# Fp8 feed-forward: the token stream quantised in three portions, the last token tile rounded and brought down in two halves

**Profile.** How to read it: one execution, slowest core, us unless ns; L and a number is a source line. 1 busy time by engine, 2 the same in 40 slices (tenths; PEclk the granted TensorE clock), 3 DMA queues, 4 the chain that set the end, 5 groups by cost and what they waited for, 6 DMA issues and landing times. The chain is left out here.

```text
span 2466.7 us, 41802 instructions
## 1 busy us (share of the span) xinstructions
PE 2311.0 (94%) x14312; PEld 1599.2 (65%) x14312; DVE 1766.8 (72%) x2886; ACT 977.2 (40%) x1356; POOL 1453.9 (59%) x830
## 2 busy tenths in 40 slices
PE   6989999999899998999999999997779799999995
PEld 5645555556799987655555578996467555555563
DVE  7876777773499998677777536984888567777726
ACT  3214444443333333444444423332421344444426
POOL 3547888886055553488888903551200088898850
PEclk8999999999799999999999989998889899999997
DMA  7563444341644333434445154431110434535300
GB/s 260 202 192 84 100 103 115 87 112 47 205 125 110 113 110 92 97 94 114 104 98 118 34 180 102 124 105 34 56 61 1 100 88 97 119 90 117 89 26 16
DMA packets 113736, 254.14 MB, mean 103 GB/s; under 512 B 45398, under 2 KB 68806, under 8 KB 112288
## 3 DMA queue, kind: packets, MB, share of 16 engines
q1 hardware_dynamic: 113632, 252.76, 38.8%
HBM read 227.59 MB, written 24.35 MB: 102 GB/s over the span
## 5 line engine op out<-in xcount | busy, mean ns | idle before, releaser
L1192 DVE TENSOR_REDUCE at_mx<-at_pm 112x1 f32<-112x500 f32 x1128 | 706.4, 668 | 268.0 <-PE at_pm L984 267.1
L958 POOL TENSOR_TENSOR at_pp<-at_p 125x896 f32<-125x896 f32 x288 | 632.7, 2198 | 155.9 <-ACT at_p L1168 155.8
L1168 ACT ACTIVATE at_p<-at_sc 125x896 f32<-125x896 f32 x576 | 497.8, 916 | 572.2 <-PE at_sc L1018 572.0
L1029 PE MATMUL at_cx<-at_p,keys_v 125*64 125x448 f32 x2304 | 495.7, 551 | 0.0
L965 POOL TENSOR_TENSOR at_pp<-at_pp 125x896 f32<-125x896 f32 x192 | 405.9, 2114 | 11.5
L1029 PEld LDWEIGHTS at_cx<-at_p,keys_v 125*64 125x64 f32 x2304 | 140.2, 136 | 209.2 <-issue 170.0
L984 PE MATMUL at_pm<-keys_kr,at_qr 64*112 64x500 f32 x1128 | 267.4, 443 | 7.5 <-DVE at_mx L1192 6.4
L2046 POOL TENSOR_TENSOR ex_al<-ex_a,ex_ah 128x896 fp32r<-128x896 f32 x64 | 137.6, 2150 | 221.5 <-ACT ex_ah L2019 221.5
L984 PEld LDWEIGHTS at_pm<-keys_kr,at_qr 64*112 64x112 f32 x1128 | 132.0, 171 | 190.0 <-DVE at_mx L1192 140.1
L1009 PE MATMUL at_sc<-at_qh,keys_kh 64*125 64x448 f32 x1152 | 220.5, 370 | 2.8 <-POOL at_ql L943 2.8
L1018 PE MATMUL at_sc<-at_shift,at_pick 64*125 64x448 f32 x1152 | 217.9, 366 | 0.0
(11 more groups left out here) (331 smaller groups left out, 3763.2 us busy)
## 6 DMA issues: line engine op xcount, KB each, us to landing
keys_kh<-keys_turned_high SPq DMA_DIRECT2D x96, 375.0 KB, 5.2
keys_kl<-keys_turned_low SPq DMA_DIRECT2D x96, 375.0 KB, 7.3
keys_kr<-keys_turned_high SPq DMA_DIRECT2D x94, 375.0 KB, 8.6
keys_v<-keys_roped SPq DMA_DIRECT2D x48, 375.0 KB
ex_cx<-choice SPq DMA_DIRECT2D x32, 336.0 KB, 4.9
ex_cx<-choice SPq DMA_DIRECT2D x32, 224.0 KB, 4.4
ex_cx<-choice SPq DMA_DIRECT2D x16, 448.0 KB, 4.5
w_f<-in_Wg SPq DMA_DIRECT2D x32, 192.0 KB, 2.9
```

Of the source, the lines that this page charges most:

```text
L958: nc.gpsimd.tensor_tensor(pp[:, slot, :, :], p[:, 2 * i % SLOTS, :, :], p[:, (2 * i + 1) % SLOTS, :, :], ALU.add).then_inc(paired.sem, 1)
L1029: last = nc.tensor.matmul(cx[64 * z:64 * z + 64, 0, 0:W], v[:, u, c, :], p[:, c % SLOTS, z, :], start=c == 0, stop=c == KC - 1)
L1168: nc.scalar.activation(p[:, c % SLOTS, :, :], sc[0:KP, c % 2, :, 0:W], ACT.Exp).then_inc(exped.sem, 1)
L1192: nc.vector.tensor_reduce(mx3[:, u, at:at + 1], pm[0:PW, m % 2, 0:MW], AX.X, ALU.max).then_inc(maxread.sem, 1)
```

**Timings so far.**

| what | us |
|---|---|
| measured, median of 3 (lowest to highest) | 2485.07 (2473.19 to 2487.82) |
| the profiled execution: its time, its span | 2468.7, 2466.7 |
| busy over the span: PE, DVE | 2311.0 (94%), 1766.8 (72%) |
| first quantising instruction of the stream, to the last addition of this stage | 1818.10 to 1928.56 |
| one DVE TENSOR_TENSOR of the rounding, 128x256, 128x1024, 128x1536 | 0.42, 1.22, 1.76 |
| one TENSOR_REDUCE of it, the same three widths | 0.41, 1.21, 1.74 |
| from 1840 to 1850: PE busy, DVE busy, granted clock | 8.63, 8.50, 0.73 |
| from 1870 to 1880: the same | 9.28, 8.80, 1.00 |
| from 1910 to 1920: the same | 4.81, 8.80, 0.85 |

**Reference program.**

```python
def _mx_dequant(t):                  # blocks of 32 along the last dimension
    blocks = t.reshape(rows, feat // 32, 32)
    max_abs = jnp.max(jnp.abs(blocks), axis=-1)
    scales = jnp.maximum(max_abs / 448.0, 1e-30)
    q = (blocks / scales[..., None]).astype(jnp.float8_e4m3fn).astype(jnp.float32)
    return (q * scales[..., None]).reshape(rows, feat)

def _mx_linear(x2d, w):
    return _mx_dequant(x2d) @ _mx_dequant(w).T
...
x2d = layernorm(x)                   # 896 x 256
gate = _mx_linear(x2d, gate_w)       # 896 x 1024
up = _mx_linear(x2d, up_w)
h = silu(gate) * up
x = x + _mx_linear(h, down_w)        # 896 x 256
```

**Change tried.** The stream is quantised in three portions: tiles 0 and 1 before everything, tiles 2 and 3 behind the rounding of h for tile 0, tiles 4 to 6 behind that for tile 1. The low parts of a portion are made between the product h of tile 1 (tile 2) and its rounding. TensorE transposes tiles 0 and 1 first, tiles 2 and 3 behind tile 0's down products, 4 and 5 behind tile 1's, and tile 6 behind gate and up of tile 3. Before, all six later tiles were quantised in one go ahead of h of tile 0. In the last tile, h is rounded in two halves of 512 columns, and the first half is transposed and multiplied while the second is rounded.

```diff
@@ -2175,6 +2175,8 @@
     links = [0]
 
     ORDER, BANKS = (0, 1, 8, 9, 10, 11, 2, 3, 4, 5, 6, 7), (0, 1, 2, 3, 4, 5, 2, 3, 4, 5, 0, 1)
+
+    PORTIONS, AFTER_GATES, AFTER_DOWN = ((0, 2), (2, 4), (4, NT)), {2: (6,)}, {0: (2, 3), 1: (4, 5)}
     with ExitStack() as ctx:
         sb, ps = arrays_of(nc, ctx, "ff")
         norm = Norm(K, ctx)
@@ -2231,26 +2233,31 @@
                     nc.vector.tensor_tensor(xl[:, :, t * 128:(t + 1) * 128], turned_x(t), xh[:, :, t * 128:(t + 1) * 128].bitcast(F32),
                                             ALU.subtract).then_inc(xlow.sem, 1)
                 norm.vector(dve, first_lows)
-                quantise_x(0, 1)
+                quantise_x(*PORTIONS[0])
                 for i in range(2, 5):
                     weights_low(i)
-                x_low(0)
+                for n in range(*PORTIONS[0]):
+                    x_low(n)
                 for i in range(5, 8):
                     weights_low(i)
-                quantise_x(1, NT)
-                nb = I // FP8_BLOCK
                 for t in range(NT):
                     dve.wait_ge(silued.sem, silued.at(t + 1))
                     dve.wait_ge(upped.sem, upped.at(t + 1))
                     link(nc.vector.tensor_tensor(h[:, :], sg[:, t % 2, :], up.rearrange("p n i -> p (n i)"), ALU.mult))
                     dve.nop().then_inc(read.sem, 1)
-                    if t == 0:
-                        for n in range(1, NT):
+                    if 1 <= t < len(PORTIONS):
+                        for n in range(*PORTIONS[t]):
                             x_low(n)
                     if t >= 2:
                         dve.wait_ge(hturned.sem, hturned.at(2 * (t - 1)))
-                    fp8_round(nc, link, h[:, :], hq[:, t % 2, :], tmp[:, 0:I], amax[:, 0:nb], scale[:, 0:nb], rscale[:, 0:nb], I)
-                    dve.nop().then_inc(hready.sem, 1)
+
+                    for part in ((slice(0, I),) if t < NT - 1 else (slice(0, I // 2), slice(I // 2, I))):
+                        n = part.stop - part.start
+                        nb = n // FP8_BLOCK
+                        fp8_round(nc, link, h[:, part], hq[:, t % 2, part], tmp[:, 0:n], amax[:, 0:nb], scale[:, 0:nb], rscale[:, 0:nb], n)
+                        dve.nop().then_inc(hready.sem, 1)
+                    if t + 1 < len(PORTIONS):
+                        quantise_x(*PORTIONS[t + 1])
                     if t:
                         dve.wait_ge(downed.sem, downed.at(t))
                         nc.vector.tensor_tensor(K.x[:, t - 1, :], K.x[:, t - 1, :], yp[:, (t - 1) % 2, 0:D], ALU.add).then_inc(added.sem, 1)
@@ -2270,7 +2277,7 @@
                     last.then_inc(wturned.sem, 1)
 
                 def turn_x(t):
-                    pe.wait_ge(xready.sem, xready.at(1 if t == 0 else 2))
+                    pe.wait_ge(xready.sem, xready.at(sum(t >= a for a, _ in PORTIONS)))
                     if t >= 2:
                         pe.wait_ge(xlow.sem, xlow.at(t - 1))
                     for c in range(2):
@@ -2290,31 +2297,46 @@
 
                 def turn_down(t):
                     pe.wait_ge(hready.sem, hready.at(t + 1))
-                    if t == 0:
-                        pe.wait_ge(xlow.sem, xlow.at(NT))
-                    for g in range(2):
+                    if t < len(PORTIONS):
+
+                        pe.wait_ge(xlow.sem, xlow.at(PORTIONS[t][1]))
+
+                    def turn(g):
                         if t:
                             pe.wait_ge(hkept.sem, hkept.at(2 * (t - 1) + g + 1))
                         for j in range(4):
                             i = 4 * g + j
                             last = nc.tensor.transpose(tp[:, g, j * 128:(j + 1) * 128], hq[:, t % 2, i * 128:(i + 1) * 128], K.ident[:, :])
                         last.then_inc(hturned.sem, 1)
+
+                    def down(i0, i1):
+                        for i in range(i0, i1):
+                            last = nc.tensor.matmul(yp[:, t % 2, 0:D], hT[:, t % 2, i, :], dT[:, i, :], start=i == 0, stop=i == 7)
+                        return last
+                    turn(0)
+                    if t == NT - 1:
+                        pe.wait_ge(hkept.sem, hkept.at(2 * t + 1))
+                        pe.wait_ge(added.sem, added.at(t - 1))
+                        down(0, 4)
+                        pe.wait_ge(hready.sem, hready.at(t + 2))
+                    turn(1)
                     pe.wait_ge(hkept.sem, hkept.at(2 * (t + 1)))
-                    if t >= 2:
+                    if 2 <= t < NT - 1:
                         pe.wait_ge(added.sem, added.at(t - 1))
-                    for i in range(8):
-                        last = nc.tensor.matmul(yp[:, t % 2, 0:D], hT[:, t % 2, i, :], dT[:, i, :], start=i == 0, stop=i == 7)
-                    last.then_inc(downed.sem, 1)
-                turn_x(0)
+                    down(4 if t == NT - 1 else 0, 8).then_inc(downed.sem, 1)
+                for t in range(*PORTIONS[0]):
+                    turn_x(t)
                 pe.wait_ge(wkept.sem, wkept.at(len(ORDER)))
                 pe.wait_ge(wlow.sem, wlow.at(8))
                 gate_up(0)
-                for t in range(1, NT):
-                    turn_x(t)
                 for t in range(NT):
                     if t + 1 < NT:
                         gate_up(t + 1)
+                    for n in AFTER_GATES.get(t, ()):
+                        turn_x(n)
                     turn_down(t)
+                    for n in AFTER_DOWN.get(t, ()):
+                        turn_x(n)
 
             @block.scalar
             def _(act):
@@ -2336,23 +2358,27 @@
                 norm.scalar(act)
                 for n in range(4, 10):
                     keep_weights(n)
-                keep_x(0)
+                for t in range(*PORTIONS[0]):
+                    keep_x(t)
                 for n in range(10, len(ORDER)):
                     keep_weights(n)
                 silu(0)
-                for t in range(1, NT):
-                    keep_x(t)
                 for t in range(NT):
                     if t + 1 < NT:
                         silu(t + 1)
+                    for n in AFTER_GATES.get(t, ()):
+                        keep_x(n)
                     for g in range(2):
                         act.wait_ge(hturned.sem, hturned.at(2 * t + g + 1))
                         if t >= 2:
                             act.wait_ge(downed.sem, downed.at(t - 1))
                         nc.scalar.copy(hT[:, t % 2, 4 * g:4 * g + 4, :].rearrange("p i n -> p (i n)"), tp[:, g, :]).then_inc(hkept.sem, 1)
+                    for n in AFTER_DOWN.get(t, ()):
+                        keep_x(n)
         norm.end()
     chain.base += links[0]
-    xready.base += 2
+    xready.base += len(PORTIONS)
+    hready.base += 1
     loaded.base += 48
     wturned.base += len(ORDER)
     wkept.base += len(ORDER)
```

**Estimate beforehand.** TensorE and VectorE take turns, then TensorE sets the pace from the third down stage, 10.92 us a tile. 13 - 2.5, about 10.5 us, plus perhaps 1 for the clock: 2485 + 11 = 2496 us, range 2483 to 2505.

**Effect.** About level: a run takes 0.42% more time than it did.

| | before | after |
|---|---|---|
| median of 20 runs, us | 2477.57 (2470.54 to 2487.82) | 2487.99 (2481.67 to 2494.91) |
| first quantising reduction of the stream to last addition of the stage, us | 110.46 | 119.73 |

The ratio is 1.0042 (95% interval 1.0031 to 1.0053): 10.4 us slower, 7.7 to 13.1. It runs from 1818.10 to 1928.56 before and from 1834.15 to 1953.88 after. It grew by 9.27 us. The profiled spans themselves, 2466.7 and 2492.3 us, differ by more, but 16.05 us of that lies ahead of the stage, in code that the change doesn't touch. In the seven traces of this document the stage starts anywhere from 1818.10 to 1834.15 us, behind the same code, while the code behind it always takes 538.1 to 539.7 us. So all times of this stage are best taken from the first reduction on.

A forecast was written before the change was run, and what follows sets the result against it.

The forecast's parts named there:

- The first products no longer cover quantising: Tile 0's gate and up products: VectorE has nothing to do until they end, 8.6 us; tile 0 goes down 5 us sooner.
- The waits for the later transposes: VectorE waits for tiles 2 and 3 to about 1856.5, then for tile 6 to about 1880; tile 2 13 us late.
- The clock: After the longer idle stretches: a lower granted clock costs perhaps 1 us more.
- Nothing is won back behind tile 3: Behind tile 2's down stage: nearly all of the 13 us stays, as TensorE sets the pace, 10.92 us a tile.
- The halved last tile: Last tile: VectorE pays 1.6 us more, but half the transposes and down products move ahead: 2.5 us back.
- the order: Quantising in portions with later transposes: tile 2 goes down near 1889 where before it was 1876.1, 13 us late.

**Why the prediction was right, and where its sizes were off.**

**The cause.** The kernel became 10.4 us slower because VectorE, which rounds every tile, was made to wait. Below, the stage is the time from the first quantising reduction to the last addition, and a tile goes down when the transposes ahead of its down products start. Up to the rounding of tile 2 VectorE stood idle 15.7 us (7.90 + 2.62 + 4.43 and two short waits, 0.76 us together), where it had stood idle 6.0 us (3.82 + 0.92 + 0.82 + 2 x 0.22). The work was hardly changed (VectorE has 18 instructions more, of 2904); its order was. With all three portions and the halves kept, but tiles 2 and 3 quantised again during the first gate and up products, and tile 6 transposed and its low part made later, so that tile 2's rounding no longer waited for it, the stage took 108.1 us, against 119.7 in the changed kernel and 110.5 before. That shows the order as the cause. Quantising early alone gave back 5.1 us, tile 6 later alone 4.8 us. The median confirms it: 10.4 us slower with the change, and with both moves the same as before (ratio 0.9997, interval 0.9981 to 1.0013).

**The first products no longer cover quantising: right.** The prediction said that VectorE would have nothing to do for 8.6 us while TensorE made gate and up of tile 0. The trace shows 7.90 us. Tile 0 went down 6.0 us earlier than before (5 forecast), which looks like the gain of the change and is soon used up.

**The waits for the later transposes: right in kind, too long.** By the prediction's times, VectorE would wait about 4 us ahead of tile 2's low part and 5.5 us ahead of tile 6's; 2.62 and 4.43 us were measured. Tile 2 was to go down 13 us late from this alone; it was 10.3. Of these 2.7 us, 0.9 lie in the first gate and up products, which took 7.7 us instead of the 8.6 of the kernel before. They reached the full clock 4.3 us after their start (granted clock 0.50 from 1844 to 1847.5, 1.00 from 1848), where it had taken 6.1 us before (0.50 from 1826 to 1831, 1.00 from 1831.8). From there on a row of two matmuls takes 0.63 us and not 1.05. The first such row in the changed kernel, then in the kernel before:

```profile
1848.00 0.63 PE L2295 MATMUL ff_bank<-ff_gh,ff_xl 128*128 128x512 f32 x2
```

```profile
1831.79 0.63 PE L2288 MATMUL ff_bank<-ff_ul,ff_xh 128*128 128x512 f32 x2
```

Another 1.2 us lie between tile 0 going down and the low part of tile 2: 10.3 us by the prediction, 9.1 measured. Most of the remaining 0.5 us lies between that low part and tile 1 going down: 9.5 us by the prediction, 9.1 measured.

**The clock: named, too small.** The prediction allowed 1 us. TensorE idled 9.20 us ahead of tile 2's transposes, and the granted clock fell. In four spans of ten microseconds of the changed kernel (start and end, length, then busy us and instructions of PE, PEld, DVE, ACT, POOL, then granted clock, DMA share and GB/s):

```profile
1884.00:1894.00 10.00, 7.55 (x35) 5.70 (x34) 5.21 (x9) 2.05 (x4) 0.00 (x0) 1.00 0.01 2
1894.00:1904.00 10.00, 1.59 (x8) 1.57 (x8) 9.57 (x12) 0.44 (x1) 0.00 (x0) 0.58 0.00 0
1904.00:1914.00 10.00, 9.33 (x33) 7.29 (x32) 8.46 (x10) 1.06 (x3) 0.00 (x0) 0.74 0.00 0
1914.00:1924.00 10.00, 9.27 (x46) 7.67 (x45) 7.07 (x9) 1.78 (x3) 0.00 (x0) 1.00 0.01 2
```

A share of 0.58 is the lower of the two levels, 1.2 GHz, for most of the ten microseconds. The eight transposes then took 1.97 us where full clock gives 1.03, and the eight down products (16 instructions in the trace) 5.78 us where it gives 3.72. That is 3.0 us, and tile 3 went down 13.86 us behind tile 2 where the pace is 10.92: 2.9 us of loss. The Trainium skill, TensorE: Matmul & The Clock Gate, "What's actually happening", calls the throttled clock the default state that activity releases; the trace agrees, with 0.58 while TensorE was busy 1.59 us of 10, and 1.00 again once it was busy 9.27 of 10. With the idle time cut to 3.7 us by the later transpose of tile 6, most of this cost stayed: 13.4 us between tiles 2 and 3, and 12.8 us with both moves. So it is no simple share of the idle time.

**Nothing is won back behind tile 3: right.** From there TensorE sets the pace in both kernels, 10.92 us a tile, and the 13.2 us stay to the last tile.

**The halved last tile: right in kind, too small.** Forecast were 2.5 us. From the product h of the last tile to the end the kernel took 15.50 us where it had taken 19.44: 3.9 us. VectorE's rounding in halves takes longer (10.16 us from 1939.75 to the signal at about 1949.91, against 8.32 whole), because a 128x512 operation takes 0.69 us and a 128x1024 one 1.22. The Trainium skill, VectorE: DVE Perf Modes, "The TRN2 errata — SBUF-src ops pay a fixed extra latency per instruction", says that on VectorE a fixed cost falls on each instruction that reads SBUF (the on-chip memory that h lies in); the trace agrees, with 0.16 us more for two halves than for one whole. Against that, half of the transposes and down products ran ahead, and behind the last rounding came only four down products (8 instructions in the trace), in 1.99 us, where there had been eight (16 instructions) in 6.54. Put alone into the kernel before, the halves made it 0.17% faster (ratio 0.9983, interval 0.9967 to 1.0), with 2.6 us less between the product h of the last tile and the end: there the last four products (the eight instructions) took 3.42 us at the low clock (0.56 granted). In the four kernels where they took 1.99 us, that distance is 15.4 to 15.5 us. So the forecast fits the case of the low clock, and the rest of the gain came from where the full clock fell, which the prediction did not work out. The portions without the halves made it 0.61% slower (0.40 to 0.82%), so the halves hid a part of the loss and caused none.

**The sum.** Forecast: 13 us for the order, 1 for the clock, 2.5 back, with rounding 11 us. Measured in the stage: 10.3 for the order, 2.9 for the clock, 3.9 back, 9.3 us; in the median of 20 runs 10.4 us. The order was put 2.7 us too high and the clock 1.9 us too low; the gain of the halves was put 1.4 us too low. The first two go against each other, and the sum before rounding, 11.5 us, is 2.2 us above the stage. That it lies closer to the median's 10.4 us is partly luck: the interval of the median is 7.7 to 13.1 us. The forecast of 2496 us started from a median of three runs, 2485 us; of 20 runs it is 2477.57, which is why 2487.99 lies 8 us below it.

**What stays open.** When TensorE's low clock falls differs between kernels with nearly the same work, by 1 to 2 us of the stage (125.37 us for the portions alone, where 123.7 follow from the other two traces). No run separates that part. Each stage time is from a single trace. Two pairs of kernels run the same program up to h of the last tile, and their traces reach it after 91.02 and 90.47 us and after 104.23 and 105.72 us, so differences under 1.5 us say nothing. The medians of the two single moves (1.0026 and 1.0019 of the kernel before, intervals 1.0007 to 1.0044 and 0.9999 to 1.004) overlap with each other and with the changed kernel's 1.0031 to 1.0053: the claims on single moves rest on the traces, and only both moves together are told from the changed kernel by the median.

**What to carry to other kernels.**

Before a long operation is cut and moved, look at what it was hidden behind: if it ran while its engine had to wait for another one anyway, moving it away leaves that wait empty (7.9 us here), and the operation is paid for again where it lands, if its engine sets the pace there. When engines run fixed programs, follow each moved item through all of them: one low part of 0.42 us, wanted before a rounding that doesn't need it, held that rounding for 4.4 us. Judge a reordering by the first milestone from which another engine sets the pace, not by the first one that comes earlier: here tile 0 was 6 us early and tile 2 was 10 us late.

**What the runs showed of the hardware that was not expected.**

The low clock after an idle time of TensorE cost nearly the same for 9.2 and for 3.7 us of idling: the eight down products of tile 2 took 5.46 to 5.78 us after the one (three kernels), 5.12 and 5.29 us after the other, and 3.72 at full clock. The eight transposes ahead of them took 1.97 us after 9.2 us of idling; after 3.7 us they took 1.97 us in one kernel and 1.09 in the other. After 2.75 us ahead of tile 1's transposes in the changed kernel the full clock stayed (1.09 us for the eight transposes, and 3.72 for the products behind them), while the kernel with the portions alone, after the same 2.75 us, showed 1.97 and 5.66 us. So the length of the idle time alone does not tell which clock follows.
